# Closing of layers on VectorE alone, room fills on ScalarE, and later bias parts on GpSimd, in a four-layer recurrent kernel

### What is the reference?

```python
def _layernorm(x, axis=-1, eps=1e-05):
    m = jnp.mean(x, axis=axis, keepdims=True)
    v = jnp.var(x, axis=axis, keepdims=True)
    return (x - m) / jnp.sqrt(v + eps)
...
    xn = _layernorm(x, axis=-1)
    s = _L1_attn_ref(xn, ...)
    g = _silu(_L1_ffn_ref(xn, ...))
    x = x + s * g
    xn = _layernorm(x, axis=-1)
    s = _L2_attn_ref(xn, ...)
    g = _silu(_L2_ffn_ref(xn, ...))
    x = x + s * g
    xn = _layernorm(x, axis=-1)
    s = _L3_attn_ref(xn, ...)
    g = _silu(_L3_ffn_ref(xn, ...))
    x = x + s * g
    return x
```

### Which lines change?

VectorE closes all four blocks; the product of the next block is issued ahead of the sum of the last, and the statistics of closed blocks are interleaved. GpSimd no longer drains at a layer's end: VectorE waits for GpSimd's last results, drains, and adds 2 to `layer_ended`. ScalarE fills nearly all constant rooms of the third layer and makes the bf16 copies that VectorE made, ahead of its copies to `xnT`. GpSimd waits for the last normalised rows, then scales the weights and splits the biases. The two reciprocal square roots of the third layer (epsilon 1e-6 and 1e-5) become one of twice the width. Output blocks are stored in the order 0 to 3. A helper `nothing` moves up in the file.

```diff
--- before.py
+++ after.py
...
@@ 
     return k.pe.e.transpose(out, src, weight(k, "ident"))
 
 
-def ended(k, line, layer):
+def ended(k, line, layer, last=()):
+
 
     done = semaphore(k, "layer_ended")
-    line.e.drain().then_inc(done, 1)
+    for result in last:
+        line.wait_ge(*result)
+    if line is not k.pool:
+        line.e.drain().then_inc(done, 2 if line is k.dve else 1)
     line.wait_ge(done, 4 * (layer + 1))
 
 
@@ 
     for n in range(len(layers[2].f.groups)):
         sp_sorted(k, layers[2].f, n)
     dst = k.out_dram.rearrange("b (t p) d -> p (b t) d", p=P)
-    for i in (0, 2, 1, 3):
+    for i in range(NBLK):
         g = slice(i * TB, (i + 1) * TB)
-        sp.wait_ge(*closer(k, k.norm[LAYERS], i).at("closed", i))
+        sp.wait_ge(*k.norm[LAYERS].dve.at("closed", i))
         sp.e.dma_start(dst[:, g, :], k.x[:, g, :]).then_inc(k.out_sem, 16)
     sp.e.wait_ge(k.out_sem, 16 * NBLK)
 
@@ 
     line.wait_ge(k.w_in[part], 32)
 
 
-def closer(k, m, i):
-    return m.dve if i < 2 else m.pool
-
-
-def close_block(k, line, signals, layer, i):
-
-    g = slice(i * TB, (i + 1) * TB)
-    line.wait_ge(*k.mixed[layer](i))
-    line.wait_ge(*k.gate[layer].act.at("gated", i))
-    line.then(line.e.tensor_tensor(k.s[:, g, :], k.s[:, g, :], k.g[:, g, :], ALU.mult))
-    line.e.tensor_tensor(k.x[:, g, :], k.x[:, g, :], k.s[:, g, :], ALU.add).then_inc(*signals.up("closed", i))
-
-
-def dve_close(k, layer):
-    for i in (0, 1):
-        close_block(k, k.dve, k.norm[layer + 1].dve, layer, i)
-
-
-def pool_close(k, layer):
-    for i in (2, 3):
-        close_block(k, k.pool, k.norm[layer + 1].pool, layer, i)
+def dve_close(k, layer, then=nothing):
+
+    dve, signals = k.dve, k.norm[layer + 1].dve
+    product = []
+    for i in range(NBLK + 1):
+        if i < NBLK:
+            g = slice(i * TB, (i + 1) * TB)
+            dve.wait_ge(*k.mixed[layer](i))
+            dve.wait_ge(*k.gate[layer].act.at("gated", i))
+            product.append(dve.step(dve.e.tensor_tensor(k.s[:, g, :], k.s[:, g, :], k.g[:, g, :], ALU.mult)))
+        if i:
+            g = slice((i - 1) * TB, i * TB)
+            dve.after(product[i - 1])
+            dve.e.tensor_tensor(k.x[:, g, :], k.x[:, g, :], k.s[:, g, :], ALU.add).then_inc(*signals.up("closed", i - 1))
+            if i > 1:
+                then(i - 2)
+    then(NBLK - 1)
 
 
 def layernorm_room(k):
@@ 
 def dve_layernorm(k, layer, room):
     dve, m = k.dve, k.norm[layer]
     st, mv, rs = room["st"], room["mv"], room["rs"]
+    steps = []
+
+    def stats(i):
+        for t in range(i * TB, (i + 1) * TB):
+            steps.append(dve.step(dve.e.bn_stats(st[:, t, :], k.x[:, t, :])))
+
+    def stats_of_closed(i):
+        dve.wait_ge(*m.dve.at("closed", i))
+        stats(i)
+
     if layer:
-        dve_close(k, layer - 1)
-    for i in range(NBLK):
-        if layer:
-            dve.wait_ge(*closer(k, m, i).at("closed", i))
-        else:
+        dve_close(k, layer - 1, stats_of_closed)
+    else:
+        for i in range(NBLK):
             dve.wait_ge(k.x_in[i], 16)
-        for t in range(i * TB, (i + 1) * TB):
-            last = dve.step(dve.e.bn_stats(st[:, t, :], k.x[:, t, :]))
-    dve.after(last)
+            stats(i)
+    dve.after(steps[-1])
     for t in range(NT):
         last = dve.step(dve.e.bn_aggr(mv[:, t, :], st[:, t, :]))
     dve.after(last)
@@ 
     ffn = dve_ffn1(k, L.f)
     interleave((dve_keys1(k, L.keys, L.room), 1), (first_steps(ffn, FIRST1_STEPS), 1))
     interleave((dve_mixer1(k, L.a), 1), (behind(dve_mixer1(k, L.b), 10), 1), (ffn, 1))
-    ended(k, k.dve, 1)
+    ended(k, k.dve, 1, [m.pool.at("s", i) for m in (L.a, L.b) for i in m.groups])
 
 
 def pool_layer1(k, L):
     weights_ready(k, k.pool, 1)
-    pool_close(k, 0)
     pool_scatter(k, L.f, 0)
     interleave((pool_mixer1(k, L.a), 1), (behind(pool_mixer1(k, L.b), 10), 1), (pool_ffn1(k, L.f), 1))
     ended(k, k.pool, 1)
@@ 
 
 
 
-def mixer2_plan(k, norm):
+def mixer2_plan(k, att):
     a = k.arena
     m = stage(k, "linear", 2)
-    m.norm = norm
-    m.var, m.rs, m.tmp = a.f32(NT), a.f32(NT), a.f32(NT)
+    m.rs = att.rs[:, NT:2 * NT]
     m.row0 = a.bf16(2)
     m.qk1, m.v9 = [a.f32(2 * P) for _ in range(2)], [a.f32(144 + 24) for _ in range(2)]
     m.atT = a.f32(P)
@@ 
     yield 1
     a, b = k.pack.at["a2_qkv"][0], k.pack.at["a2_gate"][0] + P
     qkv_gate = k.w_all[:, a:b]
-    pe.wait_ge(*m.pool.at("rooms"))
+    pe.wait_ge(*m.pool.at("row0"))
+    pe.wait_ge(*moe.pool.at("bias"))
+    pe.wait_ge(*m.act.at("rooms"))
     for t in range(NT):
         first = t % TPB == 0
         take = lambda what, signals, *result, **b: k.banks.take(pe, (m.name, what, t), signals, *result, **b)
@@ 
 
 def dve_mixer2(k, m, done):
     dve, gt, gm, ex = k.dve, m.gt, m.gm, m.ex
-    dve.then(dve.e.tensor_scalar(m.var, m.norm["sq"], LN_EPS, None, ALU.add))
-    rsqrt(k, m.rs, m.var, m.tmp)
     dve.wait_ge(*m.pe.at("bias"))
     bias = weight(k, "a2_bqkv")
     dve.e.tensor_tensor(bias, bias, k.banks.see((m.name, "bias"))[:, 0:384], ALU.add).then_inc(*m.dve.up("bias"))
-    dve.wait_ge(*m.pool.at("rooms"))
+    dve.wait_ge(*m.act.at("rooms"))
     dve.wait_ge(*m.dve.at("bias"))
     yield 1
     c8 = lambda ap: ap.rearrange("p (h c) -> p h c", c=8)
@@ 
     m.qT, m.pr = [a.bf16(8 * P) for _ in range(2)] + [weight(k, "f2_bias")[:, 320:320 + 4 * P].bitcast(BF16)], [a.f32(2 * BLK) for _ in range(4)]
     m.pm, m.mx, m.mx2, m.den = a.f32(32).rearrange("p (h c) -> p h c", c=2), a.f32(16), a.f32(16), a.f32(16)
     m.at = [a.f32(P) for _ in range(2)]
-    m.hsq, m.rs, m.sq, m.tmp, m.junk = a.f32(NT), a.f32(NT), a.f32(NT), a.f32(NT), a.f32(P)
+    m.hsq, m.rs, m.sq, m.tmp, m.junk = a.f32(NT), a.f32(2 * NT), a.f32(2 * NT), a.f32(2 * NT), a.f32(P)
     kst = lambda room: room.bitcast(BF16).rearrange("p (t g a c) -> p t g a c", t=TB, g=4, a=2)
     m.rooms = [Shared(), Shared()]
     m.rooms[0].kst, m.rooms[0].r, m.rooms[0].xT = kst(late.f32(2 * BLK)), late.f32(BLK), late.f32(BLK)
@@ 
     flat = k.s[:, i * TB:i * TB + 2, :].rearrange("p t d -> p (t d)")
     kf, rest = flat[:, 0:P], flat[:, P:2 * P]
     v4 = m.v9[i // 2][:, 0:36 * TPB].rearrange("p (t g c) -> p t g c", g=4, c=9)
+    dve.wait_ge(*m.act.at("rooms"))
+    if i // 2:
+        dve.wait_ge(*m.pool.at("rooms"))
     for half in range(2):
         t = i * TB + 2 * half
         bank = k.banks.see((m.name, "qkv", i, half))[:, 0:384].rearrange("p (t c) -> p t c", t=2)
@@ 
     yield from attention_steps(lambda i: dve_keys2(k, m, i), lambda t: dve_queries2(k, m, t), lambda t: dve_output2(k, m, t, done))
 
 
-def pool_rooms2(k, att, lin):
+def pool_scales2(k, lin):
 
     pool = k.pool
     pool.wait_ge(*lin.pe.at("bias"))
     pool.e.tensor_scalar(weight(k, "a2_qkv"), weight(k, "a2_qkv"), weight(k, "a2_g"), None, ALU.mult).then_inc(*lin.pool.up("w_scaled"))
-    pool.e.tensor_scalar(lin.row0[:, 0:1], weight(k, "row_e"), 0.0, None, ALU.is_equal)
+    pool.e.tensor_scalar(lin.row0[:, 0:1], weight(k, "row_e"), 0.0, None, ALU.is_equal).then_inc(*lin.pool.up("row0"))
+
+
+def act_rooms2(k, att, lin):
+
+    act = k.act
+    one = weight(k, "ones")
+    fill = lambda v, scale: act.e.activation(v, one[:, 0:1].to_broadcast([P, v.shape[1]]), ACT.Copy, scale=scale)
     for n in range(2):
-        pool.e.memset(lin.v9[n], 1.0)
-        last = pool.e.memset(lin.masked[n], 0.0)
-    last.then_inc(*lin.pool.up("rooms"))
-    pool.e.memset(att.v9[0], 1.0)
-    pool.e.memset(att.v9[1], 1.0)
-    pool.e.memset(att.qst, 0.0)
+        fill(lin.v9[n], 1.0)
+        last = fill(lin.masked[n], 0.0)
+    last.then_inc(*lin.act.up("rooms"))
+    fill(att.v9[0], 1.0)
     for room in att.rooms:
-        pool.then(pool.e.memset(room.kst, 0.0))
-        last = pool.e.memset(room.kst[:, :, :, :, 48:51], 1.0)
-    last.then_inc(*att.pool.up("rooms"))
+        fill(room.kst.rearrange("p t g a c -> p (t g a c)"), 0.0).then_inc(*att.act.up("zeros"))
+    fill(att.qst.rearrange("p h c -> p (h c)"), 0.0)
+    act.e.activation(att.id16, weight(k, "ident"), ACT.Copy)
+    act.e.activation(att.negU, weight(k, "negU"), ACT.Copy)
+    act.e.activation(split(att.negL, 4), again(weight(k, "negL"), 4), ACT.Copy)
+    act.wait_ge(*att.act.at("zeros"))
+    for room in att.rooms:
+        last = act.e.activation(room.kst[:, :, :, :, 48:51].rearrange("p t g a c -> p (t g a) c"),
+                                one[:, 0:96].rearrange("p (n c) -> p n c", c=3), ACT.Copy)
+    last.then_inc(*att.act.up("rooms"))
 
 
 def dve_attention_start(k, m, norm):
 
     dve = k.dve
-    dve.e.tensor_copy(m.id16, weight(k, "ident"))
-    dve.e.tensor_copy(m.negU, weight(k, "negU"))
-    dve.e.tensor_copy(split(m.negL, 4), again(weight(k, "negL"), 4))
-    dve.then(dve.e.tensor_scalar(m.sq, norm["sq"], 1e-6, None, ALU.add))
+    dve.e.tensor_scalar(m.sq[:, 0:NT], norm["sq"], 1e-6, None, ALU.add)
+    dve.then(dve.e.tensor_scalar(m.sq[:, NT:2 * NT], norm["sq"], LN_EPS, None, ALU.add))
```

(21 more changed lines are left out.)

### Where does the old version spend its time?

The page is one execution under the profiler, slowest core; times in us unless marked ns, Lnnn a source line. Parts: engine busy times, 40 slices in busy tenths (PEclk is TensorE's granted clock), DMA queues, the critical chain, the costliest instruction groups (busy, mean ns, idle before and its releaser), DMA issues.

```text
span 1867.7 us, 24895 instructions
## 1 busy us (share of the span) xinstructions
PE 1399.0 (75%) x8989; PEld 889.5 (48%) x9006; DVE 1003.2 (54%) x2880; ACT 701.4 (38%) x1604; POOL 333.6 (18%) x440
## 2 busy tenths in 40 slices
PE   4799838699764368777877888886397169799995
PEld 3475636488663243433344444443154135465563
DVE  5543474333553757877556555663132555575577
ACT  3265413344211134444633445555143132434442
POOL 0131343401462400000003000011300300132232
PEclk8899977799976578888886999997599557899997
DMA  9000000110010300000011000000100000000000
GB/s 330 15 1 1 1 0 21 55 54 24 23 29 17 157 1 1 1 1 1 2 46 35 11 12 14 14 15 17 42 26 23 20 0 0 1 1 0 1 1 23
DMA packets 44855, 48.46 MB, mean 26 GB/s; under 512 B 3776, under 2 KB 40896, under 8 KB 43456
## 3 DMA queue, kind: packets, MB, share of 16 engines
q1 hardware_dynamic: 38528, 37.42, 5.9%
q0 software_dynamic: 4096, 8.40, 1.5%
q10 hardware_dynamic: 2112, 1.05, 0.2%
HBM read 30.34 MB, written 16.52 MB: 25 GB/s over the span
## 4 chain that ended last, share of the span: by engine, by line
PE 40%; DVE 18%; ACT 7%; issue 3%; POOL 2%; DMA 0%; POOLq 0%; ACTq 0%; DVEq 0%; another core or an unknown queue 0%
PE banks L334 35%; PE banks L338 4%; DVE weights L2379 3%; ACT arena L2457 2%; DVE arena L2063 1%; PE banks L2302 1%; POOL sorted L1623 1%; ACT weights L2309 1%; ACT arena L1992 1%; POOL xn L1640 1%; DVE arena L1847 1%; DVE arena L1844 1%; DVE arena L955 1%; ACT arena L1828 0%; DVE s L2870 0%
## 5 line engine op out<-in xcount | busy, mean ns | idle before, releaser
L334 PE MATMUL banks<-arena 128*32 128x128 f32 (+7 forms) x3538 | 434.0, 321 | 50.6 <-POOL arena L1396 25.7
L334 PEld LDWEIGHTS banks<-arena 128*128 128x128 f32 (+3 forms) x3538 | 320.5, 179 | 135.8 <-issue 87.5
L334 PE MATMUL banks<-weights 128*128 128x128 f32 (+11 forms) x1627 | 323.4, 350 | 23.0 <-DVE weights L2379 5.5
L334 PEld LDWEIGHTS banks<-weights 128*128 128x128 f32 (+5 forms) x1644 | 171.0, 155 | 185.7 <-issue 134.9
L334 PE MATMUL banks<-arena,weights 128*32 128x512 f32 (+12 forms) x938 | 165.8, 569 | 57.4 <-DVE arena L933 11.6
L2379 DVE TENSOR_REDUCE weights<-banks 128x1 f32<-128x512 f32 (+5 forms) x344 | 184.2, 596 | 36.0 <-PE banks L334 35.8
L2457 ACT ACTIVATE arena<-banks 128x512 f32<-128x512 f32 x288 | 153.6, 606 | 90.1 <-PE banks L334 88.8
L334 PE MATMUL banks<-xnT,weights 128*128 128x512 f32 (+3 forms) x344 | 177.9, 653 | 1.6 <-DVE weights L2826 0.9
L338 PE MATMUL banks<-weights,arena 128*128 128x128 f32 (+1 forms) x672 | 125.6, 298 | 68.1 <-DVE arena L955 21.7
L334 PE MATMUL banks<-weights,arena 128*128 128x128 f32 (+3 forms) x1024 | 147.9, 300 | 15.3 <-ACT arena L897 3.6
L334 PEld LDWEIGHTS banks<-weights,arena 128*128 128x128 f32 (+1 forms) x1024 | 113.2, 175 | 63.0 <-issue 29.3
(11 more groups left out here) (376 smaller groups left out, 1815.3 us busy)
## 6 DMA issues: line engine op xcount, KB each, us to landing
arena<-w_in SPq DMA_DIRECT2D x2, 2048.0 KB, 9.5
weights<-w_in SPq DMA_DIRECT2D x2, 1838.0 KB, 17.7
sorted<-s SPq DMA_DIRECT2D x2, 1472.0 KB, 21.8
results<-arena SPq DMA_DIRECT2D x46, 64.0 KB, 1.5
sorted<-s SPq DMA_DIRECT2D x1, 2560.0 KB, 26.4
arena<-sorted SPq DMA_DIRECT2D x5, 512.0 KB, 4.2
results<-arena SPq DMA_DIRECT2D x20, 128.0 KB, 1.8
xnT<-sorted SPq DMA_DIRECT2D x10, 256.0 KB, 3.0
```

The costliest lines, as they stand in the source:

```text
L334: return k.pe.e.matmul(out, lhsT, rhs, start=start, stop=stop, skip_group_check=True)
```

### How long did it take before?

| what | value |
|---|---|
| time, median of 3 runs | 1875.0 us (1874.15 to 1878.22) |
| time of the profiled execution | 1868.97 us |
| span in its profile | 1867.7 us |
| busy: TensorE / VectorE / ScalarE / GpSimd | 1399.0 / 1003.2 / 701.4 / 333.6 us |
| mean granted TensorE clock | 0.844 |
| end of first, second and third layer in the trace | about 266, 604 and 1468 us |
| start of the closing that ends the kernel | 1857.6 us |

### Faster or slower?

Faster: a run takes 0.59% less time than it did.

The changed kernel takes 1862.8 us (median of 10 runs, 1856.4 to 1872.1) where the kernel before takes 1874.4 us (10 runs, 1871.5 to 1878.2). The ratio is 0.9941, with a 95% interval of 0.9922 to 0.9961: some 11 us less, between 7 and 15. So the two traces lie 6.7 us apart (spans 1861.0 and 1867.7 us), and the total is read from the runs, the stretches from the traces.

A forecast was written before the change was run, and what follows sets the result against it. The prediction saw the path around the change on VectorE and GpSimd, with no matrix work. Gains 2.4 + 0.9 + 0.9 + 0.3 + 5.4 + 4 = 13.9 us, less 1, gave 1862 us, range 1856 to 1869.

The forecast's parts named there:

- Closing: Layer ends and kernel's end: undisturbed closing operations take 0.69 us, gaining 0.9, 0.9 and, after the third layer, about 0.3.
- Rooms: Head of the third layer: ScalarE's fills remove 7.0 us of VectorE idling, 3 given back for bias parts; gain 4.
- Later loss: Later in the third layer: some gain may be lost where streams wait for one another; 1 us taken off.
- the strongest way to a slower kernel: Third layer's head: bias parts hold TensorE's queue, streams mesh worse at lower clock; about 1880 us, chance of slower 0.03.
- Barrier: End of the second layer: waiting for GpSimd's result instead of its drain leaves some 0.3 us; gain 2.4.
- Square root: Head of the third layer: eleven tiny operations, undisturbed by GpSimd's bias parts, take 2.3 us instead of 7.7; gain 5.4.

### Why was the prediction right in its total, and wrong in three of its terms?

The predicted time, 1862 us, met the measured 1862.8 us. That it came so near is luck: the sum had the gain of the closing 5.1 us too small, that of the rooms 3.8 too large, and the later loss some 3 too small. The prediction had named, as the strongest way to a slower kernel, bias parts that hold the ropes and later work at a lower granted clock. Both show in the traces. The first took back nearly the whole gain of the rooms; how far the second belongs to the change stays open.

**The main cause.** The kernel is faster chiefly because VectorE closes the layers alone and no longer waits for GpSimd's drain. With only these two put into the kernel before it took 9.7 us less (ratio 0.9948, interval 0.9931 to 0.9966) of the 11 us that the whole change gave. Everything else of the change, put in alone, gave 2.1 us, and its interval (0.9974 to 1.0003) includes no change. The traces share the main part out as 7.2 us for the closing at four places and 2.4 for the barrier at one; this division is read from traces, not from timed runs.

**Barrier: right.** The prediction said that VectorE waited 2.4 us too long behind the second layer. The gap between GpSimd's last result and the first closing operation went from 2.72 to 0.33 us. With the new signal alone it was 0.32 us, and nothing moved at the first and third layer.

**Closing: mis-sized, 2.1 predicted, 7.2 in the traces.** The prediction took eight operations of 0.69 us with gaps of 0.04, 5.8 us in all. That is the pitch of an operation that waits for the one ahead. Independent ones start 0.60 us apart, and in the new order all are independent of their neighbour, so the last closing takes 4.9 us and not 5.8. With each sum right behind its own product, on VectorE alone, it took 5.4. The larger misses were at two places, behind the third layer (0.3 predicted, 2.0 in the traces) and at the kernel's end (0.9 and 2.5). Behind the third layer VectorE first prepares weights. With GpSimd beside it that took 5.36 us, alone 2.28. Of these 3.1 us the closing and its statistics behind it gave back 1.1 (8.15 us before, with two blocks to close, 9.25 now with four). The heavy part of it, before and after:

```profile
1469.48 3.83 DVE L3016 SCALAR_TENSOR_TENSOR weights<-weights 128x768 f32<-128x768 f32 x2
```

```profile
1467.76 1.83 DVE L3036 SCALAR_TENSOR_TENSOR weights<-weights 128x768 f32<-128x768 f32 x2
```

At the end the closing itself gave 1.8 us (6.7 to 4.9), and the kernel ended 2.6 us behind the last sum and not 3.3. Before, the last store was issued 0.4 us behind that sum (1864.8 against 1864.39 us), now at once (1858.4 against 1858.37). The first and the last of VectorE's closing operations there, before and after:

```profile
1857.65 1.74 DVE L410 TENSOR_TENSOR s<-s,g 128x512 f32<-128x512 f32 x1 [0.21 <-DVEq L344]
...
1862.76 1.63 DVE L411 TENSOR_TENSOR x<-x,s 128x512 f32<-128x512 f32 x1
```

```profile
1853.47 1.29 DVE L418 TENSOR_TENSOR s<-s,g 128x512 f32<-128x512 f32 x2 [0.21 <-DVEq L352]
...
1857.08 1.29 DVE L422 TENSOR_TENSOR x<-x,s 128x512 f32<-128x512 f32 x2
```

**Square root: right.** The prediction said that its tiny operations were held by GpSimd's bias parts and would take 2.3 us undisturbed: 5.4 us gained. It went from 7.74 to 2.32 us. The lines that show why, first before, with a bias operation beside it, then in the changed kernel:

```profile
616.00 1.25 POOL L2598 CAST arena<-weights 8x1280 bf16<-8x1280 f32 x1
616.02 1.25 DVE L353 TENSOR_TENSOR weights<-weights 128x16 f32<-128x16 f32 x1
```

```profile
611.01 0.18 DVE L360 SCALAR_TENSOR_TENSOR weights<-weights 128x16 f32<-128x16 f32 x1
611.22 0.18 DVE L361 TENSOR_TENSOR weights<-weights 128x16 f32<-128x16 f32 x1
```

**Rooms: the step that failed, 4 predicted, 0.2 in the trace.** The prediction saw 7.0 us of idle time go, a second square root fall away, and gave back 3 for the bias parts behind the rows. The idle time went, but six of the seven rope operations of VectorE's first block now have a bias operation beside them. The seven take 11.6 us where before they took 3.0: 8.6 us given back and not 3. That is more than the 7.5 us by which the step starts earlier; some 1.3 us came back behind the ropes, where the second square root had stood (2.3 us, 639.46 to 641.73 in the trace of before). TensorE's first turn of key parts came 26.98 us after the first normalised row before and 26.80 after. With five of the six bias operations left out it came after 19.26 us, so the contention costs 7.5 us.

The contention was moved, from the square root to the ropes, and not removed. Moving the bias parts to the closing shortened the ropes to 3.1 us and lengthened closing and statistics from 8.0 to 15.9; from the first closing operation to the first turn of key parts it took 37.6 us against 38.4. VectorE has two-operand work in all three places, and each bias operation of GpSimd that met it held one operation. The Trainium skill, "SBUF — State Buffer", section "Summary: rules for kernel authors", says that when VectorE has two SBUF inputs while the GpSimd operation reads SBUF, the second to issue waits until the first has finished. The trace agrees: VectorE's rope operation, issued at 622.34 us behind GpSimd's at 622.22, took 2.67 us beside GpSimd's 2.50, against 0.42 alone. The statistics, with one input, kept their 0.27 us each in the kernel with early bias parts.

**Later loss: under-sized, 1 predicted, some 4 seen.** The direct gains are 15.2 us, and the runs show some 11. In the one trace of the changed kernel a stretch of over 600 us with the same matmuls took 9.1 us longer, at a granted clock of 0.84 instead of 0.87. This rises and falls from one execution to the next: over the ten runs of the changed kernel the time was the shorter the higher the mean granted clock (correlation -0.78, 0.8 us for each 0.001). In four kernels with the new order of the head (fills on ScalarE and bias parts, or the one left of them, behind the rows) this stretch took 613.9 to 615.4 us at 0.84 to 0.85, in four whose bias parts come before the rows 605.6 to 608.5 us at 0.86 to 0.87. The one with five of the six bias operations left out is among the long ones (615.4), so it is not their contention that lengthens it. That points to a give-back tied to the new head, and agrees with that head alone gaining 2.1 us at the end, at most 4.9, where 5.6 were gained at its place.

But each of these stretches is from one execution, and stretches in which nothing was changed vary too. The first layer, the same in all eight kernels, ended between 266.5 and 272.7 us. The kernel with the bias parts at the closing was not the faster one in its timed runs (1868.0 us), although it had the shorter stretch in its trace, and its mean clock over eight runs was 0.837, lower than the changed kernel's 0.842 and the kernel before's 0.843. Whether the arrangement of the head lowers the clock behind it, or eight traces fell so, stays open. The Trainium skill, "TensorE: Matmul & The Clock Gate", section "HAM oscillation — how this bites in real kernels", tells of matmuls with pauses between them that fall back to the lower clock again and again. The trace of the changed kernel shows both levels in turn over this stretch: 1.00 of full speed (2.4 GHz) from 725 to 750 us, 0.50 (1.2 GHz) from 780 to 785 and again from 845 to 850. Why the share of the lower one differs, it does not show.

### What carries over to other kernels?

When one engine slows another, the gain of moving its work depends on what the slowed engine does in the new place, and not only on the idle time in the old one: list the slowed engine's two-operand instructions there and let each last as long as the one beside it. Two engines that hold each other up may be no faster at half a job each than one of them at all of it: four operations of VectorE beside GpSimd took 6.7 us, all eight of them alone 4.9. At a barrier, wait for an engine's result rather than for its drain, and check a total that came out right term by term.

### What did the runs show of the hardware?

- GpSimd's drain is slow to signal: its last result ended at 601.34 us and VectorE was released at 604.06, 2.72 us later. VectorE waiting for the result and draining itself needed 0.33 us.
- VectorE's 128x512 float32 operations of two inputs last 0.69 us each, but start 0.60 us apart when the next does not wait for the last, and 0.72 us apart when it does.
- With a GpSimd operation beside it, each 0.42 us operation of VectorE with two inputs lasted until shortly behind the end of GpSimd's: 1.47 to 1.52 us beside 1.24 to 1.35, 2.55 and 2.67 beside 2.50. Statistics were not held: in the kernel before, sixteen took 3.18 us beside GpSimd's bias parts and 3.18 us with GpSimd idle.
